# Moving the gate broadcast of the next expert from behind the eleventh W1 chunk to behind the tenth

### What is the reference?

```python
h = relu(einsum('td,ndf->ntf', flat, shared_w1) + shared_b1[:, None, :])
shared_out = einsum('ntf,nfd->td', h, shared_w2) + shared_b2.sum(0)
out = flat + shared_out
scores = sigmoid(flat @ centroids.T) + bias
vals, idx = top_k(scores, 4)
gating = zeros_like(scores).at[arange(T)[:, None], idx].set(vals)
gating = gating / clip(gating.sum(-1, keepdims=True), 1e-08)
def step(acc, ew):
    w1, b1, w2, b2, g = ew
    hj = relu(flat @ w1 + b1)          # 2048 -> 1408
    yj = hj @ w2 + b2                  # 1408 -> 2048
    return (acc + yj * g[:, None], None)
```

### What does the change do?

The block that makes the gate tile of the next expert stood behind the whole loop over chunks; it now stands inside it, at the end of chunk 9, that is ahead of the matmuls of chunk 10 in TensorE's order, and on VectorE between the gate multiplies of chunks 9 and 10. Its instructions are the same. `fc` runs from 0 to 10. The issue of the last two W2 loads isn't moved.

```diff
@@ inside the loop over fc, after the gate multiply of the chunk
             h_fc_dv[fc] = sb.mark("dv")
+            if fc == 9 and 2 <= e_i + 1 < NE:
+                jn = e_i + 1 - 2
+                npar = (e_i + 1) % 2
+                sb.wait("tensor", "dv", g_state["g_dv"])
+                sb.wait("tensor", "dv", gb_read_dv[npar])
+                for b in (2, 3):
+                    pa_wait_t(b)
+                for nt in range(2):
+                    sb.do("tensor",
+                          (lambda e, jn=jn, nt=nt:
+                           e.matmul(PA[:, 1024 + nt * 512: 1024 + (nt + 1) * 512],
+                                    oneh_sb[:, jn * 128:(jn + 1) * 128],
+                                    G_bf[0:16, nt * 512:(nt + 1) * 512],
+                                    start=True, stop=True, skip_group_check=True)),
+                          "pe", 1)
+                mgb = sb.mark("pe")
+                sb.wait("vector", "pe", mgb)
+                sb.do("vector", (lambda e, npar=npar: e.tensor_copy(gbb[npar][:, :], PA[:, 1024:2048])), "dv", 1)
+                pa_set_free(2, "dv")
+                pa_set_free(3, "dv")
+                gb_done_dv[npar] = sb.mark("dv")
         h_ready_dv = sb.mark("dv")
...
         emit_w2c_chunk(9)
         emit_w2c_chunk(10)
-
-        if e_i + 1 < NE and e_i + 1 >= 2:
-            jn = e_i + 1 - 2
...
-            gb_done_dv[npar] = sb.mark("dv")
 
         if e_i == NE - 1:
             ln2_state["safe_pe"] = sb.mark("pe")
```

### Where does the old version spend its time?

How to read it: one execution, slowest core, us unless ns; L and a number is a source line. 1 busy time by engine, 2 the same in 40 slices (tenths; PEclk the granted TensorE clock), 3 DMA queues, 4 the chain that set the end, 5 groups by cost and what they waited for, 6 DMA issues and landing times.

```text
span 4393.9 us, 47864 instructions; the slowest of 8 cores (4378.5 to 4393.9 us)
## 1 busy us (share of the span) xinstructions
PE 3827.6 (87%) x19678; PEld 1916.8 (44%) x20016; DVE 984.5 (22%) x2172; ACT 811.6 (18%) x1170; POOL 223.3 (5%) x427
## 2 busy tenths in 40 slices
PE   2876776677678899999999999999999999999997
PEld 1544554454444344444444444444444444444443
DVE  2224213412423410121121121121122112112112
ACT  0234324423434301001001100100100100100115
POOL 0000000000000001001000000100100100100000
PEclk8887887788788999999999999999999999999999
DMA  9101101110142346326426525524623632642552
GB/s 150 30 1 29 29 14 16 29 30 1 29 77 77 49 68 106 59 48 106 73 38 100 85 39 88 96 41 75 106 48 58 106 61 45 106 76 40 96 89 84
DMA packets 65127, 274.44 MB, mean 62 GB/s; under 512 B 7406, under 2 KB 7918, under 8 KB 60816
## 3 DMA queue, kind: packets, MB, share of 16 engines
q0 software_dynamic: 60704, 253.99, 34.7%
q1 hardware_dynamic: 4208, 17.37, 1.1%
HBM read 516.84 MB, written 8.39 MB: 120 GB/s over the span
## 4 chain that ended last, share of the span: by engine, by line
PE 75%; DMA 8%; DVE 6%; ACT 5%; issue 5%; DVEq 0%; ACTq 0%; POOLq 0%; POOL 0%; SPq 0%
PE PP L954 30%; PE PP L873 26%; DMA ar<-w1x 6%; PE PP L502 5%; PE PP L482 5%; PE PP L573 3%; PE PP L453 2%; ACT ar L346 2%; DVE ar L332 2%; PE PP L412 2%; DMA ar<-xs 2%; PE PP L311 1%; DVE ar L324 1%; ACT ar L399 1%; PE PP L384 1%
## 5 line engine op out<-in xcount | busy, mean ns | idle before, releaser
L954 PE MATMUL PP<-ar 128*128 128x512 bf16 x6209 | 1386.6, 383 | 55.0 <-DVE ar L932 45.5
L873 PE MATMUL PP<-ar 128*128 128x512 bf16 x6208 | 1381.9, 379 | 36.3 <-DMA ar<-w1x 20.6
L954 PEld LDWEIGHTS PP<-ar 128*128 128x128 bf16 x6336 | 623.5, 99 | 817.5 <-issue 89.1
L873 PEld LDWEIGHTS PP<-ar 128*128 128x128 bf16 x6336 | 611.4, 98 | 803.8 <-issue 90.2
L887 ACT ACTIVATE ar<-PP,b_sb 128x512 bf16<-128x512 f32 x396 | 250.4, 683 | 2540.3 <-PE PP L873 2533.7
L977 DVE SCALAR_TENSOR_TENSOR ar<-PP,ar 128x512 f32<-128x512 f32 x576 | 357.8, 684 | 1034.5 <-PE PP L954 1023.3
L412 PE MATMUL PP<-ar 128*128 128x128 bf16 x1152 | 118.5, 269 | 305.4 <-DVE ar L393 197.2
L899 DVE TENSOR_TENSOR ar<-ar 128x1024 bf16<-128x1024 bf16 x176 | 121.9, 692 | 1128.0 <-ACT ar L887 1128.0
L412 PEld LDWEIGHTS PP<-ar 128*128 128x128 bf16 x1152 | 91.5, 120 | 332.1 <-issue 332.1
L502 PE MATMUL PP<-ar 128*128 128x256 bf16 x2048 | 224.9, 273 | 0.0
L482 PE MATMUL PP<-ar 128*128 128x512 bf16 x1008 | 221.5, 379 | 0.8
(11 more groups left out here) (102 smaller groups left out, 1159.6 us busy)
## 6 DMA issues: line engine op xcount, KB each, us to landing
ar<-w1x POOLq DMA_DIRECT2D x198, 512.0 KB, 6.3
ar<-w2x POOLq DMA_DIRECT2D x198, 512.0 KB, 8.4
ar<-wqkv POOLq DMA_DIRECT2D x8, 2048.0 KB, 14.6
ar<-wqkv POOLq DMA_DIRECT2D x8, 1024.0 KB, 21.1
ar<-xs POOLq DMA_DIRECT2D x4, 2048.0 KB, 37.6
ar<-wo POOLq DMA_DIRECT2D x2, 4096.0 KB, 40.4
ar<-xo SPq DMA_DIRECT2D x8, 1024.0 KB, 10.0
out<-ar SPq DMA_DIRECT2D x16, 512.0 KB, 2.8
```

Of the source, the lines that this page charges most:

```text
L873: e.matmul(PA[:, bank * 512:(bank + 1) * 512], W1c[pp][:, dc * 128:(dc + 1) * 128], xhat[:, dc * 1024 + nt * 512: dc * 1024 + (nt + 1) * 512],
L954: e.matmul(PP[:, bank * 512:(bank + 1) * 512], H_sb[:, fc * 1024 + ti * 128: fc * 1024 + (ti + 1) * 128], W2c[:, fc * 2048 + (bank % 4) * ...
```

### How long did it take before?

| what | value |
|---|---|
| time (the faster of two runs) | 4392.8 us |
| profiled execution: its own time | 4395.4 us |
| its span on the slowest core | 4393.9 us |
| TensorE matmuls busy | 3827.6 us (87%) |
| VectorE busy | 984.5 us (22%) |
| ScalarE busy | 811.6 us (18%) |
| mean granted TensorE clock, cores 0 to 7 | 0.931 to 0.935 |
| idle of TensorE before L954 that ended with the copy in L932 | 45.5 us, 16 times |
| idle of TensorE before L873 that ended with a W1 load | 20.6 us, 52 times |
| chain that ended last: TensorE | 75% of the span |

### Did it help?

About level: a run takes 0.19% less time than it did.

The change made the kernel a little faster: the ratio of the times is 0.9981, with a 95% interval of 0.9972 to 0.999, which is about 8 us of 4393. In some executions one die or both ran at a lower clock and took some per cent longer; the medians and ratios here leave them out, for two of the experiments that leaves a single time and no ratio, and of one trace only cores 4 to 7 are read for it.

The account below looks back on a forecast made before the run. It took TensorE to set the time where the change acts: per expert 5.66 us becomes 3.84, saving 1.82, 16 times: 29 us, taken as 26 off 4392.8. Forecast 4367 us, 8 times in 10 between 4350 and 4400.

Parts of the forecast that it names:

- the new stop: After chunk 9, gate matmuls wait 1.62 us for its ReLU to free banks 2 and 3, then run 0.60 us.
- what ended the old stop: Between an expert's stages, W2 waits 3.50 us for ReLU, gate multiply and the copy holding banks 2 and 3.
- the clock's price before: Behind the old stop the clock is granted at 0.75 over 6.8 us, losing 1.7 us per expert, 27 us in all.
- all of the clock's cost would come back: Behind both new stops the clock stays at 1.00, as behind the last expert's 1.62 us stop, saving 27 us.
- strongest case to the other side: The clock falls after each of the two shorter stops: 7.24 us per expert instead of 5.66, kernel 4418 us.
- stops and waits: Per expert, 3.50 us of stop and 0.46 of weight wait become 1.62 + 1.62 + 0.60; 2 us gained in all.
- a W1 wait: A 0.46 us weight wait ahead of each expert's last W1 chunk, said to hide in the new stop.

### Why was the prediction wrong?

**The measured outcome and its main cause.** The change took about 8 us off 4393 (ratio 0.9981, 0.9972 to 0.999), where 26 us were forecast. The old stop before the second stage of each expert cost the clock as well as the wait; the change splits it in two, and the first of the two new stops still brings the clock down at 53 of 128 places, against 94 of 128 before. Time at half clock in the expert stage (first W1 matmul to last W2 matmul) went from 52.0 to 27.7 us per core. Some 4 us of the 52.0 fell into the stops themselves, where nothing runs and a low clock costs nothing, so the matmul time lost to it went from 24.0 to 13.8 us, which gives back 10.2 us. Stops and waits together took some 3 us more, and the stage became 7.0 us shorter. That the lost clock is the cause was shown by filling the idle time of the new stop with matmuls whose result is thrown away: the stop was no shorter, the clock stayed up and the stage was 12.7 us shorter (ratio 0.9947).

**Right: what ended the old stop.** The prediction said that W2 stood behind the ReLU, the gate multiply and the copy, because the copy held banks 2 and 3. With the gate tile in banks 6 and 7 and nothing moved, the stop went from 3.50 to 1.68 us and the kernel to 0.9879 of its time.

**Right: the new stop.** It said that the gate matmuls would now wait for chunk 9's ReLU. They do, 1.51 us each time, 24.1 us per core. With banks 6 and 7 in the changed kernel that wait is gone and the ratio is 0.9897.

**Right in size, with some luck: the clock's price before.** It took 27 us from one window of 0.75 and 16 experts. Keeping TensorE at work in the old stop, with its length unchanged, made the stage 24.6 us shorter, 21.9 us of it by the clock. But the clock didn't fall 1.7 us' worth in each of 16 experts: it fell at 94 of 128 places, 12 per core, and at 19 of them it stayed down twice as long. The two departures partly cancel.

**The step that failed: that all of the clock's cost would come back.** The prediction read a clock of 1.00 behind the last expert's stop of 1.62 us and gave it to both new stops. But the first of them isn't that stop: it has 1.51 us of idleness and then 0.52 us of gate matmuls with 16 rows, 2.0 us between full-size matmuls. It had added those 0.60 us to the time and not to the length of the stop. Behind it the last W1 chunk takes 8.77 us where the clock falls and 7.08 us where it doesn't. With the gate matmuls taken out of it, the stop of 1.62 us brought the clock down nowhere. So 10.2 us of the clock came back and not 27. Its strongest case to the other side, the clock falling behind both stops everywhere, didn't occur either: no fall began behind the second stop.

The Trainium skill, in "TensorE: Matmul & The Clock Gate", Part 1 on the clock gate, says that the window in which the clock gate judges activity runs freely and isn't reset by the kernel, and that the point at which the clock changes varies for that reason. The trace agrees as far as the outcome goes: the same stop of 1.51 us idle lowered the granted clock to 0.76 at 2680 us and left it at 1.00 at 3634 us. That the window's position is the reason, no run here shows.

**The smaller step: stops and waits.** The prediction put the two new stops at 3.84 us against 3.96 for the old stop and a W1 wait, a gain of 2 us in all; the stage lost about 3. Back-to-back matmuls start 0.22 us apart but are drawn 0.38 us long, so a stop costs 0.16 us more than its idle time. Counted from start to start, the old stop cost 3.60 us and the new ones 2.19 and 1.78, together 3.97. Over 16 experts the stops cost 7.4 us more, of which 1.8 us come from the first, whose old stop cost only 2.17 us. The other waits of over 0.3 us fell by 5.5 us per core and shorter ones rose by 1.3 us. Waits for W1 loads are among them: they went from 18.2 to 14.6 us per core, 0.23 us per expert, where 0.46 from a single row had been counted.

### What carries over to other kernels?

When a small operation stands in the way of a buffer, look for a free buffer before looking for another place: putting the gate tile into two PSUM banks that the chunks didn't use was worth 1.2% with nothing moved, the move alone 0.2%. When a stop is split, price the clock behind each part by the whole stretch between full-size matmuls, small matmuls in it included, and not by the idle time alone; and since the clock falls at some of the like places and not at others, count the falls over all experts and cores instead of reading one window.

### What did the runs show of the hardware?

- A stop of 1.51 us idle and 0.52 us of 16-row matmuls brought the granted clock to its lower level (1.2 GHz, half of 2.4) at 53 of 128 places, some 2.9 us idle behind 0.60 us of such matmuls at 94 of 120, 1.48 us idle behind them at none of 8, and 1.62 us of bare idleness, or 0.60 us of them with 1.08 us idle, at none of 128. In the first case the fall begins 0.6 to 1.8 us after the gate matmuls start, when full-size work has begun again.
- Gaps between full-size matmuls with no small ones in them brought it down at none of 66 places where they were 1.7 to 2.1 us long, and at 15 of 23 where they were 2.3 to 3.3 us.
- Twelve matmuls whose result is thrown away, in a stop whose length they don't change, made the expert stage 24.6 us shorter in the kernel before; 21.9 us of it are matmul time that the lower clock had cost.
- A fall behind the new stop costs 1.7 us of matmul time: 8.77 against 7.08 us for 32 matmuls. Behind the old one 19 of 94 falls lasted twice as long as the others.
